# A graph network's edge and node updates: preparation rearranged, and receiver one-hot and edge state of a chunk stacked on 128 partitions, its chunks on two column halves

## The chip, the cores and the metric

The kernel runs on one core of one Trainium2 chip. The metric is device time in microseconds (us). Three executions of the kernel before took 15949.08 us in the median, 15897.7 to 15977.9 us.

## The reference

A graph of 12,500 nodes with 16 features and 400,000 edges with 8 attributes, sorted by receiver (`dst`). First a graph convolution, then a network of encoders, two edge steps and a decoder; every MLP is linear, SiLU, linear with 64 hidden features, and `ln` a layer norm:

```python
h = relu(layer_norm(x))
x = x + segment_sum((h / sqrt(out_deg))[src], dst) / sqrt(in_deg)
n = ln(mlp(relu(layer_norm(x)), node_enc))
e = ln(mlp(edge_attr, edge_enc))
for s in range(2):
    e = e + ln(mlp(concat(e, n[src], n[dst]), edge_blk[s]))
    n = n + ln(mlp(concat(n, segment_sum(e, dst)), node_blk[s]))
return x + mlp(n, dec)
```

## The kernel before, in words

**Work and tiles.** The edges are cut into 391 rounds of 1024 edges. A round is two chunks of 512 edges, c = 0 and c = 1; features of chunk 0 lie on partitions 0 to 63 and those of chunk 1 on 64 to 127, edges along the columns. Because edges are sorted, all receivers of a chunk lie in a window of 64 nodes whose first node is in `base_sb`. One fp32 matmul shows in the trace as two weight loads and two matmuls, since it is done in two passes.

**Stages.** A set-up block normalises x and copies the edge lists to padded arrays (L280 to L390). `edge_lists` makes sender lists, local receiver numbers and degrees in 25 blocks (L673 to L855). `scaled_senders` writes the table of scaled node features, 32 floats a node of which 16 are features, one is 1.0 and the rest 0 (L877 to L916). `first_layer` prepares all weights (centring, biases in three bf16 parts, L1593 to L1634) and then runs 391 rounds, each with the edge encoder and the graph convolution: the gathered sender rows lie beside the encoded edges and are summed by receiver with them. `edge_step` runs the 391 rounds of a message step, twice; in the first (`keep=True`, called step 0 here) the new edge state is stored, in the second (step 1) it is not. Node updates of 13 tiles are woven into the last rounds of each stage.

**One round n of `edge_step`**, by engine; each engine runs its own loop, buffers are four deep and an instruction waits for semaphores.

- SP (it issues DMAs in order): the sender list of round n (L1705); then for round n-2 the local receiver numbers `dlb` (L1714), the two receiver slices `win` (L1717), the edge state `e` (L1720, in step 0 after `new_ok` of round n-6); then the store of `new` of round n-6 (L1699).
- POOL: eight indirect gathers of sender rows (L1747, a *batch* in what follows), after the list of round n has landed and after `pre` of round n-4.
- PE: `sums` and `turn` of round n-3 (L1763, L1772, the latter in step 0 only), the second linear layer of round n-1 (L1782, L1786), then the hidden layer of round n in one accumulator `h_ps`: receiver slices by one-hot (L1798), first weights by edge state (L1800), and four identity matmuls that add the gathered sender rows (L1803), the last of which posts `pre`.
- ACT: square and root for the layer norm (L1825, L1827), SiLU (L1833), with table loads between (L1819).
- DVE: the one-hots `oha` and `ohb` (L1864, L1867), adding the sums into `agg` (L1892), the new edge state (L1900, `new_ok`), the layer norm's scaling (L1875 to L1879).

The lines on which most rests:

```python
pool: landed(pool, list_in, n); wait(pool, pre, n.back(4))
sp:   if keep: wait(sp, new_ok, n.back(4))
      sp.dma_start(e[n.b][:, :], edge_d[...]).then_inc(e_in[n.b], 16)
pe:   nc.tensor.matmul(h_ps[n.half][:, :], win[n.b][:, :], oha[n.half][:, :], start=True, stop=False)
      nc.tensor.matmul(h_ps[n.half][:, :], w_in[:, :], e[n.b][:, :], start=False, stop=False)
dve:  v.scalar_tensor_tensor(new[n.b][:, :], t_ps[:, :], col("g"), e[n.b][:, :], ALU.mult, ALU.add).then_inc(new_ok, 1)
```

`first_layer` has the same form with rows of 32 floats gathered (L1389), the attribute turn (L1425) and the hidden layer (L1418); its gathers wait for `sum_ok` of round n-4 (posted at L1437).

Of the kernel before, what the change touches and what calls it, by code (L numbers as in the profile page):

```python
# [5 lines left out]
ALU = mybir.AluOpType  # L6
ACT = mybir.ActivationFunctionType
# [5 lines left out]
P = 128  # L13
# [15 lines left out]
HI = NODES // P  # L29
LATE = 16  # L30
# [4 lines left out]
XG = 32  # L35
DEG_ROW = XROW + X_DIM
# [133 lines left out]
def gnn_kernel(nc, x, src, dst, edge_attr, w, out):  # L170
    with ExitStack() as ctx:
# [13 lines left out]
        xg_d = dram("sender_x", (NODES, 32))  # L185
# [58 lines left out]
        with ExitStack() as c1:  # L244
# [29 lines left out]
            pad_a = c1.enter_context(nc.sbuf_tensor("pad_a", [P, 8 * 1024], F32))  # L274
            zero_list = [enc_w0, nenc_w0, dec_w0, *w1.values(), *ew0, *nw0]
            with nc.Block() as block:
# [21 lines left out]
                def _(act):  # L298
# [10 lines left out]
                    act.dma_start(attr_d[N_EDGES:, :].rearrange("(p q) c -> p (q c)", p=P),  # L309
                                  pad_a[:, 0:E_DIM * q]).then_inc(s_at, 16)  # L310

                    act.wait_ge(s_var, 1)
                    nc.scalar.activation(rinv[:, :], red[:, :], ACT.Sqrt, bias=eps_c[:, 0:1], scale=1.0 / X_DIM).then_inc(s_dev, 1)
# [3 lines left out]

                    act.wait_ge(s_dst, 48)
# [120 lines left out]
        edge_lists(nc, src_d, dst_d, base_d, local_d, lists_d, base_sb, deg, row_bf, ident, count_sb, load_weights)  # L439
# [233 lines left out]
def edge_lists(nc, src_d, dst_d, base_d, local_d, lists_d, base_sb, deg, row_bf, ident, count_sb, load_weights):  # L673


    with ExitStack() as ctx:
        def sb(name, shape, dt=F32):
# [4 lines left out]
        base_col = sb("base_col", [P, MAX_BLOCKS], I32)  # L682
# [19 lines left out]
        zeros = sb("zeros", [P, P], BF16)  # L702
        t_ps = ctx.enter_context(nc.psum_tensor("el_tps", [P, 512], F32))
        d_ps = ctx.enter_context(nc.psum_tensor("el_dps", [P, 512], F32))
        base_in, base_ok, rows_in, rows_f, digits, digits_ok, tr_done, lists_ok, lists_out, onehots, hist, zero_ok, deg_ok = (
            sem(k) for k in ("base_in", "base_ok", "rows_in", "rows_f", "digits", "digits_ok", "transposed", "lists_ok", "lists_out",
                             "onehots", "hist", "zero_ok", "deg_ok"))
        passed = sem("passed")
# [5 lines left out]
        with nc.Block() as block:  # L714
# [5 lines left out]
            def _(sp):  # L720

                sp.dma_start(base_sb[0:1, :], base_d.rearrange("(a c) -> a c", a=1)).then_inc(base_in, 16)
                for j in range(TILES):
                    sp.dma_start(base_col[j:P:TILES, :], base_d.rearrange("(k c) -> c k", k=MAX_BLOCKS),
                                 allow_slow_non_contiguous=True).then_inc(base_in, 16)
                blocks = load_count(sp, count_sb, "blocks")
# [21 lines left out]
                rows(0)  # L748
                with sp.Fori(1, blocks) as k:
                    rows(k)  # L750
                    store(k - 1)
# [5 lines left out]
            def _(act):  # L757
                def body(k):
                    act.wait_ge(rows_in, k * 32 + 32)
                    if later(k):  # L760
                        act.wait_ge(tr_done, k)
                        act.wait_ge(lists_out, k * 32)
                    nc.scalar.activation(srow_f[:, :], srow[:, :], ACT.Copy)
# [8 lines left out]
                blocks = load_count(act, count_sb, "blocks")  # L772
                act.wait_ge(base_ok, 1)
                body(0)
                with act.Fori(1, blocks) as k:
                    body(k)

            @block.vector
            def _(dve):
# [5 lines left out]
                dve.wait_ge(zero_ok, 3)  # L785
                dve.wait_ge(base_in, 16 * (TILES + 1))
                v.tensor_scalar(base_sb[:, :], base_sb[:, :], LAST_BASE, None, ALU.min)
                v.tensor_scalar(minus_base[:, :], base_col[:, :], float(LAST_BASE), -1.0, ALU.min, ALU.mult).then_inc(base_ok, 1)
# [38 lines left out]
                dve.wait_ge(zero_ok, 4)  # L827

            @block.tensor
            def _(pe):  # L830
                pe.wait_ge(zero_ok, 3)
                nc.tensor.matmul(d_ps[0:NHI, 0:P], zeros[:, 0:NHI], zeros[:, :], start=True, stop=False, skip_group_check=True)

                def body(k):
                    pe.wait_ge(rows_f, k + 1)
                    if later(k):
                        pe.wait_ge(lists_ok, k)
                    nc.tensor.transpose(t_ps[:, 0:P], srow_f[:, :], ident[:, :])
# [39 lines left out]
def scaled_senders(nc, hx, deg, xg_d):  # L878

    with ExitStack() as ctx:  # L880
# [5 lines left out]
        rs, rows = sb("rs", [P, P]), sb("rows", [P, P, 32])  # L886
        dstep, root_ok, zeroed, rows_ok, out_done = (sem(k) for k in ("dve_step", "root_ok", "zeroed", "rows_ok", "rows_out"))
        with nc.Block() as block:
            @block.gpsimd
            def _(pool):  # L890
                nc.gpsimd.memset(rows[:, :, X_DIM:], 0.0).then_inc(zeroed, 1)

            @block.sync
            def _(sp):
                sp.wait_ge(rows_ok, 1)
                sp.dma_start(xg_d.rearrange("(p q) c -> p q c", q=P), rows[0:HI, :, :]).then_inc(out_done, 16)
                sp.wait_ge(out_done, 16)

            @block.vector
            def _(dve):  # L900
                v = nc.vector
                v.tensor_scalar(rs[:, :], deg[:, :], 1.0, None, ALU.max).then_inc(dstep, 1)
                dve.wait_ge(zeroed, 1)
                v.memset(rows[:, :, X_DIM:X_DIM + 1], 1.0)
                dve.wait_ge(root_ok, 1)
                v.reciprocal(rs[:, :], rs[:, :]).then_inc(dstep, 1)
                dve.wait_ge(dstep, 2)
                v.tensor_tensor(rows[:, :, 0:X_DIM], hx[:, :, :],
                                rs[:, :].rearrange("p (r j) -> p r j", j=1).broadcast_to([P, P, X_DIM]),
                                ALU.mult).then_inc(rows_ok, 1)  # L910
# [1036 lines left out]
```

## Time and profile before

| what | us |
|---|---|
| median of three executions | 15949.08 |
| profiled execution, own time | 15955.26 |
| its span, first to last instruction | 15953.5 |
| PE / PE weight load / DVE / ACT / POOL busy, share of span | 66% / 48% / 32% / 34% / 56% |
| preparation, up to the first round | 0 to about 594 |
| first layer, its rounds | about 594 to 5535 |
| edge step 0, its rounds | about 5572 to 10985 |
| edge step 1, its rounds and the last nodes | about 10985 to 15953 |

No engine is busy all the time, so a busy share doesn't name the bound; the waits of POOL, which begins each round, do. "remote" as the releaser of a wait means that the profile finds no instruction that ended just before the wait did.

### The profile page before, as it was taken

Reading aid. Unit: us, or ns where it says so; the run is one execution under the profiler, and the core shown is the slowest. Engines: PE = TensorE matmul, PEld = TensorE weight load, DVE = VectorE, ACT = ScalarE, POOL = GpSimd, SP = SyncE. Lnnn points to the kernel's source line nnn. Section 1 sums busy time; section 2 is a strip of 40 time slices with the busy share of each in tenths; the row PEclk is TensorE's granted clock in tenths of the full one; section 3 lists DMA queues with packets and bytes.
Section 4 is the critical chain, followed back from the end, with each engine's and each line's share of the span. In section 5 each row is a group of like instructions: output and inputs, shape, how many; then the busy total and the mean of one; then the engine's idle time right before and its main releaser. Section 6 shows DMA issues by size and latency. Waiting matters only on the chain. (4 is left out here: it accounts for less than half of the span.)

```text
span 15953.5 us, 218248 instructions
## 1 busy us (share of the span) xinstructions
PE 10529.6 (66%) x65478; PEld 7642.0 (48%) x65478; DVE 5069.2 (32%) x10138; ACT 5405.5 (34%) x8542; POOL 8914.9 (56%) x9489
## 2 busy tenths in 40 slices
PE   5677777777887755666656666665666666666666
PEld 4566666666666633334434444443334443444444
DVE  8522222233333322222323333332222222222223
ACT  0233333333333333333333333333333333333333
POOL 1355565555655555555555555554666666565565
PEclk8655555555555566666767767776666767666777
DMA  2111111111111122222222222222222222222222
GB/s 72 26 35 35 34 35 35 35 40 39 41 40 40 41 67 67 69 69 71 72 69 77 76 75 78 76 76 64 56 55 56 56 55 58 57 57 59 57 58 51
DMA packets 1517674, 886.58 MB, mean 56 GB/s; under 512 B 1048158, under 2 KB 1208559, under 8 KB 1516542
## 3 DMA queue, kind: packets, MB, share of 16 engines
q1 hardware_dynamic: 1118967, 572.55, 13.2%
q0 software_dynamic: 302816, 257.43, 8.2%
q10 hardware_dynamic: 95408, 51.01, 1.2%
q8 instruction: 199, 3.26, 0.1%
q14 instruction: 284, 2.33, 0.0%
HBM read 642.59 MB, written 253.38 MB: 56 GB/s over the span
## 5 line engine op out<-in xcount | busy, mean ns | idle before, releaser
L1747 POOL DMA_INDIRECT edge_blk_g<-sender_part,edge_blk_lst x6256 | 5905.5, 944 | 4469.9 <-issue 1809.5
L1389 POOL DMA_INDIRECT fl_gx<-sender_x,fl_lst x3128 | 2952.9, 944 | 2026.1 <-issue 887.6
L1819 ACT ACT_TABLE_LOAD x1564 | 2006.6, 1283 | 59.3 <-ACTq L953 31.8
L1782 PE MATMUL edge_blk_yps<-b_parts,one_bf 96*128 96x256 bf16 x1564 | 403.6, 352 | 2383.8 <-ACT edge_blk_h L1833 2276.9
L1892 DVE SCALAR_TENSOR_TENSOR agg<-edge_blk_aggps,vecs,agg 64x64 f32 x1564 | 441.7, 282 | 4207.4 <-remote 3961.9
L1786 PE MATMUL edge_blk_yps<-w_edge_blk,edge_blk_h 64*128 64x64 f32 x12512 | 1408.1, 376 | 506.0 <-issue 504.9
L1803 PEld LDWEIGHTS edge_blk_hps<-ident,edge_blk_g 128*128 128x128 f32 x6256 | 1135.4, 246 | 1224.1 <-issue 1215.3
L1825 ACT ACTIVATE edge_blk_sq<-edge_blk_yps 128x512 f32<-128x512 f32 x782 | 466.7, 597 | 3646.9 <-remote 3001.6
L1798 PE MATMUL edge_blk_hps<-edge_blk_oha,edge_blk_win 128*128 128x512 f32 x1564 | 1502.2, 1051 | 206.0 <-issue 188.9
L1786 PEld LDWEIGHTS edge_blk_yps<-w_edge_blk,edge_blk_h 64*128 64x128 f32 x12512 | 1253.8, 280 | 724.4 <-issue 723.6
L1803 PE MATMUL edge_blk_hps<-ident,edge_blk_g 128*128 128x128 f32 x6256 | 1132.7, 325 | 488.7 <-issue 475.5
L1800 PE MATMUL edge_blk_hps<-edge_blk_e,ew 128*128 128x512 f32 x1564 | 1304.9, 923 | 122.1 <-issue 120.6
L1833 ACT ACTIVATE edge_blk_h<-edge_blk_hps,vecs 128x512 f32<-128x512 f32 x782 | 533.4, 682 | 2390.8 <-remote 2122.2
L1875 DVE TENSOR_REDUCE edge_blk_red<-edge_blk_sq 128x8 f32<-128x512 f32 x782 | 535.7, 685 | 2465.3 <-issue 1672.6
L1782 PEld LDWEIGHTS edge_blk_yps<-b_parts,one_bf 96*128 96x128 bf16 x1564 | 104.0, 105 | 2530.1 <-ACT edge_blk_h L1833 2071.7
L1437 PE MATMUL fl_aggps<-fl_ohb,fl_gx 128*96 128x64 f32 x6256 | 1056.2, 358 | 46.6 <-issue 45.6
L1437 PEld LDWEIGHTS fl_aggps<-fl_ohb,fl_gx 128*96 128x96 f32 x6256 | 1055.1, 275 | 57.4 <-issue 56.6
L1484 ACT ACT_TABLE_LOAD x782 | 1003.3, 1283 | 29.6 <-PEq L80 15.8
L1800 PEld LDWEIGHTS edge_blk_hps<-edge_blk_e,ew 128*128 128x128 f32 x1564 | 486.2, 311 | 906.8 <-issue 905.7
L1490 ACT ACTIVATE fl_sq<-fl_yps 128x512 f32<-128x512 f32 x391 | 233.4, 597 | 2008.3 <-remote 1776.9
L1447 PE MATMUL fl_tps<-ident,fl_gx 128*64 128x128 f32 x6256 | 858.6, 422 | 65.5 <-issue 60.2
L1408 PE MATMUL fl_yps<-w_edge_enc,fl_h 64*128 64x64 f32 x6256 | 774.3, 404 | 143.5 <-issue 142.8
(270 smaller groups left out, 12282.0 us busy)
## 6 DMA issues: line engine op xcount, KB each, us to landing
edge_blk_e<-edge_state SPq DMA_DIRECT2D x782, 256.0 KB
edge_state<-fl_e SPq DMA_DIRECT2D x391, 256.0 KB
edge_blk_dlb<-local_dst SPq DMA_DIRECT2D x1564, 64.0 KB
edge_blk_g<-sender_part,edge_blk_lst POOLq DMA_INDIRECT x6256
edge_state<-edge_blk_new SPq DMA_DIRECT2D x391, 256.0 KB
fl_gx<-sender_x,fl_lst POOLq DMA_INDIRECT x3128
edge_blk_win<-receiver_part SPq DMA_DIRECT2D x1564, 16.0 KB
fl_attr<-attr_slots SPq DMA_DIRECT2D x391, 32.0 KB
```

Of the source, the lines that this page charges most:

```text
L1389: pool.indirect_dma_start(out=gx[n.b][:, j % TILES, j // TILES, D:], out_offset=None, in_=xg_d, in_offset=bass.IndirectOffsetOnAxis(ap=lst ...
L1408: ins = nc.tensor.matmul(y_ps[:, c, D * i:D * i + D], h[n.half][q, P * i:P * i + P], w_mid[q, q], start=False, stop=i == TILES - 1)
L1437: ins = nc.tensor.matmul(to, gx[n.b][:, i, c, :], ohb[n.b][:, c * TILES + i, :], start=i == 0, stop=i == TILES - 1)
L1447: ins = nc.tensor.matmul(t_ps[64 * c:64 * c + 64, P * i:P * i + P], gx[n.b][:, i, c, 0:D], ident[:, :], start=True, stop=True)
L1484: nc.scalar.activation(idle[:, k:k + 1], eps_c[:, :], func)
L1747: pool.indirect_dma_start(out=g[n.b][:, i, 64 * c:64 * c + 64], out_offset=None, in_=ps_d, in_offset=bass.IndirectOffsetOnAxis(ap=lst[n.b] ...
L1786: ins = nc.tensor.matmul(y_ps[:, c, D * i:D * i + D], h[n.half][q, P * i:P * i + P], w_mid[q, q], start=False, stop=i == TILES - 1)
L1798: nc.tensor.matmul(h_ps[n.half][:, :], win[n.b][:, :], oha[n.half][:, :], start=True, stop=False)
L1800: nc.tensor.matmul(h_ps[n.half][:, :], w_in[:, :], e[n.b][:, :], start=False, stop=False)
L1803: ins = nc.tensor.matmul(h_ps[n.half][:, P * i:P * i + P], g[n.b][:, i, :], ident[:, :], start=False, stop=i == TILES - 1)
L1819: nc.scalar.activation(idle[:, k:k + 1], eps_c[:, :], func)
L1875: v.tensor_reduce(red[:, :], sq[:, :, :], AX_X, ALU.add).then_inc(red_ok, 1)
```

## The change

**Preparation.** The zeros for the padding of the attributes shrink from 8192 to 600 columns, and ACT issues the gather of `window_base` before its root instead of behind it. In `edge_lists` four element-wise DMAs into `base_col` become one contiguous load into `base_row`, which DVE spreads and PE turns; `agg` is zeroed by ACT there, and no longer by DVE in `first_layer`. The table of senders holds 16 floats a node instead of 32 and is written in two halves; the columns of ones and zeros are set once in the gather buffers by DVE. Before the first round only the weights of the edge encoder are centred; DVE does the other five MLPs in rounds 4, 5 and 7 of the first layer and PE in round 6.

**Both edge steps.** A buffer `eo` of 128 partitions holds for each chunk its edge state on its own 64 partitions and the receiver one-hot on the other 64. The weights `win` hold the first weights on the diagonal blocks and the receiver slices on the off-diagonal ones. Two fp32 matmuls of 128 x 128 by 512 columns become four of 128 x 64 by 256 columns, chunk 0 into partitions 0 to 63 of the accumulator, chunk 1 into 64 to 127. Since a chunk's halves of `eo` lie apart, the edge state is loaded by two DMAs, and the one-hot and the new edge state are each made by two DVE instructions of 64 partitions.

```diff
@@ set-up @@
-            pad_a = c1.enter_context(nc.sbuf_tensor("pad_a", [P, 8 * 1024], F32))
+            pad_a = c1.enter_context(nc.sbuf_tensor("pad_a", [P, E_DIM * pad_q], F32))
@@ edge_lists @@
+                sp.dma_start(base_row[:, :], base_d.rearrange("(k c) -> k c", k=MAX_BLOCKS)).then_inc(base_in, 16)
                 sp.dma_start(base_sb[0:1, :], base_d.rearrange("(a c) -> a c", a=1)).then_inc(base_in, 16)
-                for j in range(TILES):
-                    sp.dma_start(base_col[j:P:TILES, :], base_d.rearrange("(k c) -> c k", k=MAX_BLOCKS),
-                                 allow_slow_non_contiguous=True).then_inc(base_in, 16)
+                nc.scalar.activation(agg[:, :], zero_col[:, 0:1].broadcast_to([P, NODES]), ACT.Copy).then_inc(agg_zero, 1)
@@ scaled_senders @@
-                sp.dma_start(xg_d.rearrange("(p q) c -> p q c", q=P), rows[0:HI, :, :]).then_inc(out_done, 16)
+                for k, q in enumerate(halves):
+                    sp.wait_ge(rows_ok, k + 1)
+                    sp.dma_start(xg_d.rearrange("(p q) c -> p q c", q=P)[:, q, :], rows[0:n_hi, q, :]).then_inc(out_done, 16)
@@ first_layer, gathers and DVE's part of the weights @@
-                            out=gx[n.b][:, j % TILES, j // TILES, D:], out_offset=None, in_=xg_d,
+                            out=gx[n.b][:, j % TILES, j // TILES, D:D + X_DIM], out_offset=None, in_=xg_d,
+                    if n.n == 4:
+                        centre(others)
+                    elif n.n == 5:
+                        centre_bias(others)
...
+                    elif n.n == 7:
+                        dve.wait_ge(s_rows, 2)
...
-                v.memset(agg[:, :], 0.0).then_inc(zeroed, 1)
@@ edge_step, SP @@
-                    sp.dma_start(e[n.b][:, :], edge_d[bass.ds(n.n, 1)].rearrange("a p c -> (a p) c")).then_inc(e_in[n.b], 16)
+                    for c in range(2):
+                        q = slice(64 * c, 64 * c + 64)
+                        sp.dma_start(eo[n.b][q, c, :], edge_d[bass.ds(n.n, 1), q, :].rearrange("a p c -> (a p) c")).then_inc(e_in[n.b], 16)
@@ edge_step, PE @@
-                    nc.tensor.matmul(h_ps[n.half][:, :], win[n.b][:, :], oha[n.half][:, :], start=True, stop=False)
-                    landed(pe, e_in, n)
-                    nc.tensor.matmul(h_ps[n.half][:, :], w_in[:, :], e[n.b][:, :], start=False, stop=False)
+                    landed(pe, e_in, n, 32)
+                    for k in range(0, CHUNK, CHUNK // 2):
+                        for c in range(2):
+                            q = slice(64 * c, 64 * c + 64)
+                            nc.tensor.matmul(h_ps[n.half][q, k:k + CHUNK // 2], win[n.b][:, q], eo[n.b][:, c, k:k + CHUNK // 2],
+                                             start=k == 0, stop=False)
@@ edge_step, DVE @@
-                    wait(dve, pre, n.back(2))
-                    v.tensor_tensor(oha[n.half][:, :], dlb[n.b][:, :], keys[:, WIN:WIN + 1].broadcast_to([P, CHUNK]),
-                                    ALU.is_equal).then_inc(oha_ok, 1)
+                    wait(dve, pre, n.back(4))
+                    for c in range(2):
+                        k = slice(64 - 64 * c, 128 - 64 * c)
+                        ins = v.tensor_tensor(eo[n.b][k, c, :], dlb[n.b][k, :], keys[k, WIN:WIN + 1].broadcast_to([64, CHUNK]), ALU.is_equal)
+                    ins.then_inc(oha_ok, 1)
-                    v.scalar_tensor_tensor(new[n.b][:, :], t_ps[:, :], col("g"), e[n.b][:, :], ALU.mult, ALU.add).then_inc(new_ok, 1)
+                    for c in range(2):
+                        q = slice(64 * c, 64 * c + 64)
+                        ins = v.scalar_tensor_tensor(new[n.b][q, :], t_ps[q, :], col("g")[q, :], eo[n.b][q, c, :], ALU.mult, ALU.add)
+                    ins.then_inc(new_ok, 1)
```

On SP, in a round of step 0 in the steady state, the kernel before has this order from the receiver slices to the store of the new edge state (`edge_state`) and the next list (`tile_lists`); a semaphore's name can be that of an earlier use of it:

```order
L1717 DMA edge_blk_win<-receiver_part 64x64
L1720 ISA [waits fl_oh_ok]
L1720 DMA edge_blk_e<-edge_state 128x512
L1699 ISA [waits fl_oh_ok]
L1699 DMA edge_state<-edge_blk_new 128x512
L1705 ISA [waits fl_e_out1,fl_one_added]
L1705 DMA edge_blk_lst<-tile_lists 128x16
```

and the changed kernel this:

```order
L1771 DMA edge_blk_win<-receiver_part 64x64
L1776 ISA [waits fl_oh_ok]
L1776 DMA edge_blk_eo<-edge_state 64x512
L1776 ISA
L1776 DMA edge_blk_eo<-edge_state 64x512
L1753 ISA [waits fl_oh_ok]
L1753 DMA edge_state<-edge_blk_new 128x512
L1759 ISA [waits fl_e_out1,fl_one_added]
```

The wait for the new edge state stands where it stood; between it and the next list there is one DMA issue more.

On DVE, in the same round, before, from the one-hots to the layer norm of the next:

```order
L1864 TENSOR_TENSOR edge_blk_oha<-edge_blk_dlb,edge_blk_keys 128x512 [waits fl_h_ok,fl_attr_in3]
L1867 TENSOR_TENSOR edge_blk_ohb<-edge_blk_keys,edge_blk_lst 128x512 [waits fl_list_in3]
L1892 SCALAR_TENSOR_TENSOR agg<-edge_blk_aggps,vecs,agg 64x64
L1892 ISA [waits edge_blk0_one_added]
L1892 SCALAR_TENSOR_TENSOR agg<-edge_blk_aggps,vecs,agg 64x64
L1900 SCALAR_TENSOR_TENSOR edge_blk_new<-edge_blk_tps,vecs,edge_blk_e 128x512 [waits fl_vector_rows,fl_e_ok]
L1875 TENSOR_REDUCE edge_blk_red<-edge_blk_sq 128x8 [waits fl_red_ok]
```

and now:

```order
L1925 TENSOR_TENSOR edge_blk_eo<-edge_blk_dlb,edge_blk_keys 64x512
L1928 TENSOR_TENSOR edge_blk_ohb<-edge_blk_keys,edge_blk_lst 128x512 [waits fl_list_in3]
L1953 SCALAR_TENSOR_TENSOR agg<-edge_blk_aggps,vecs,agg 64x64
L1953 ISA [waits edge_blk0_one_added]
L1953 SCALAR_TENSOR_TENSOR agg<-edge_blk_aggps,vecs,agg 64x64
L1963 SCALAR_TENSOR_TENSOR edge_blk_new<-edge_blk_tps,vecs,edge_blk_eo 64x512 [waits fl_e_ok]
L1963 SCALAR_TENSOR_TENSOR edge_blk_new<-edge_blk_tps,vecs,edge_blk_eo 64x512
L1936 TENSOR_REDUCE edge_blk_red<-edge_blk_sq 128x8 [waits fl_red_ok]
```

The first row of the second piece is the later of two one-hots; the new edge state takes two instructions of 64 partitions, one behind the other, ahead of the layer norm.

On PE, before, from the second layer of the round before to the gathered rows:

```order
L1786 MATMUL edge_blk_yps<-w_edge_blk,edge_blk_h 128x64 x8
L1798 MATMUL edge_blk_hps<-edge_blk_oha,edge_blk_win 128x512 [waits fl_sum_ok,fl_g_in1]
L1800 MATMUL edge_blk_hps<-edge_blk_e,ew_0 128x512 [waits fl_const_step]
L1803 MATMUL edge_blk_hps<-ident,edge_blk_g 128x128 [waits fl_e_out1]
L1803 MATMUL edge_blk_hps<-ident,edge_blk_g 128x128 x3
```

and now:

```order
L1842 MATMUL edge_blk_yps<-w_edge_blk,edge_blk_h 128x64 x8
L1858 MATMUL edge_blk_hps<-edge_blk_eo,edge_blk_win 64x256 [waits fl_const_step,fl_sum_ok,fl_g_in1]
L1858 MATMUL edge_blk_hps<-edge_blk_eo,edge_blk_win 64x256 x3
L1862 MATMUL edge_blk_hps<-ident,edge_blk_g 128x128 [waits fl_e_out1]
L1862 MATMUL edge_blk_hps<-ident,edge_blk_g 128x128 x3
```

Two matmuls have become four of half the columns and half the output partitions, and all three waits (receiver slices, one-hot, edge state) stand ahead of the first.

## Rows read from the trace of the kernel before

**Rows 1.** Steps 0, 1: length, busy PE, PEld, DVE, ACT, POOL, clock, DMA share, GB/s.

```profile
5572.00:10985.00 5413.00, 3357.76 (x20005) 2182.42 (x20005) 1664.83 (x3251) 1793.81 (x2791) 2952.58 (x3128) 0.70 0.27 72
10985.00:15953.00 4968.00, 3097.06 (x18467) 1995.21 (x18467) 1363.64 (x2873) 1806.08 (x2806) 2952.94 (x3128) 0.70 0.23 56
```

**Rows 2.** Waits of POOL in step 0, 5576 to 10985 (us in total, times, longest).

```profile
POOL edge_blk_g L1747 <- DMA edge_blk_lst<-tile_lists: 976.2, 103, 58.5
POOL edge_blk_g L1747 <- remote: 503.4, 182, 8.5
```

**Rows 3.** The same in step 1, 10990 to 15900.

```profile
POOL edge_blk_g L1747 <- remote: 815.2, 291, 8.4
POOL edge_blk_g L1747 <- DMA edge_blk_lst<-tile_lists: 64.8, 4, 63.8
```

**Rows 4.** Timeline of a round of step 0 (start, length, instruction, idle before it).

```profile
7008.61 1.05 PE L1803 MATMUL edge_blk_hps<-ident,edge_blk_g 128*128 128x128 f32 x8
7011.63 0.94 POOL L1747 DMA_INDIRECT edge_blk_g<-sender_part,edge_blk_lst  x1 [0.30 <-issue]
7014.74 0.69 ACT L1833 ACTIVATE edge_blk_h<-edge_blk_hps,vecs 128x512 f32<-128x512 f32 x1 [3.52 <-remote]
7015.44 0.94 POOL L1747 DMA_INDIRECT edge_blk_g<-sender_part,edge_blk_lst  x1 [2.87 <-remote]
```

**Rows 5.** Timeline of another place in step 0, 7114 to 7126.

```profile
7114.31 0.70 DVE L1892 SCALAR_TENSOR_TENSOR agg<-edge_blk_aggps,vecs,agg 64x64 f32 x2 [17.36 <-remote]
7115.06 0.75 DVE L1900 SCALAR_TENSOR_TENSOR edge_blk_new<-edge_blk_tps,vecs,edge_blk_e 128x512 f32<-128x512 f32 x1
7115.98 0.35 SPq L1720 DMA_DIRECT2D edge_blk_e<-edge_state  x1
7116.51 0.36 SPq L1699 DMA_DIRECT2D edge_state<-edge_blk_new  x1
7117.70 0.34 SPq L1705 DMA_DIRECT2D edge_blk_lst<-tile_lists  x1
7118.20 0.67 ACT L1833 ACTIVATE edge_blk_h<-edge_blk_hps,vecs 128x512 f32<-128x512 f32 x1
7120.77 0.94 POOL L1747 DMA_INDIRECT edge_blk_g<-sender_part,edge_blk_lst  x1 [8.92 <-DMA edge_blk_lst<-tile_lists]
7124.64 1.05 PE L1803 MATMUL edge_blk_hps<-ident,edge_blk_g 128*128 128x128 f32 x8
7125.73 0.69 ACT L1833 ACTIVATE edge_blk_h<-edge_blk_hps,vecs 128x512 f32<-128x512 f32 x1 [1.08 <-issue]
```

**Rows 6.** The page's groups of the two matmuls (busy us, mean ns).

```profile
L1798 PE MATMUL edge_blk_hps<-edge_blk_oha,edge_blk_win 128*128 128x512 f32 x1564 | 1502.2, 1051 | 206.0 <-issue 188.9
L1800 PE MATMUL edge_blk_hps<-edge_blk_e,ew 128*128 128x512 f32 x1564 | 1304.9, 923 | 122.1 <-issue 120.6
```

**Rows 7.** Set-up: DMA issue (KB, us to landing), busy times 12 to 28.3.

```profile
attr_slots<-pad_a ACTq DMA_DIRECT2D x1, 3372.0 KB, 17.8
12.00:28.30 16.30, 0.00 (x0) 0.00 (x0) 2.23 (x8) 1.28 (x1) 0.65 (x5) 1.00 0.93 373
```

**Rows 8.** Timeline of set-up and the start of `edge_lists`.

```profile
28.33 2.29 DVE L863 TENSOR_REDUCE red_x<-xp 128x128 f32<-128x2048 f32 x1 [13.85 <-DMA xp<-in_x]
62.10 32.35 SPq L724 DMA_DIRECT2D el_base_col<-window_base  x4
100.34 0.29 DVE L804 TENSOR_SCALAR el_s_lo<-el_srow 128x128 int32<-128x128 int32 x1 [0.27 <-DMA el_drow<-dst_slots]
```

**Rows 9.** Timeline from `scaled_senders` to the first layer's rounds.

```profile
553.93 0.29 DVE L1593 TENSOR_REDUCE wmean<-w_edge_enc 128x1 f32<-128x128 f32 x1 [11.86 <-PEq L80]
593.78 0.39 PE L1425 MATMUL fl_atps<-ident,fl_attr 128*64 128x128 f32 x1 [24.72 <-issue]
624.04 0.94 POOL L1389 DMA_INDIRECT fl_gx<-sender_x,fl_lst  x1 [24.55 <-PE fl_aggps L1437]
636.42 0.94 POOL L1389 DMA_INDIRECT fl_gx<-sender_x,fl_lst  x1 [2.69 <-remote]
```

More of the change, by code:

```diff
@@ L670, in _, with edge_lists @@
                         place(t, False)
-def edge_lists(nc, src_d, dst_d, base_d, local_d, lists_d, base_sb, deg, row_bf, ident, count_sb, load_weights):
+def edge_lists(nc, src_d, dst_d, base_d, local_d, lists_d, base_sb, deg, row_bf, ident, count_sb, load_weights, agg):
     with ExitStack() as ctx:
@@ L748, in _ @@
                 rows(0)
+                blocks = load_count(sp, count_sb, "blocks")
                 with sp.Fori(1, blocks) as k:
@@ L1458, in body, with rest_of_weights @@
                         nodes.pe_late(pe, i, j)
+                    elif isinstance(n.m, int):
+                        rest_of_weights(n)
+                def rest_of_weights(n):
+                    if n.n != 6:
+                        return
+                    pe.wait_ge(s_diag, 2)
+                    for k in range(len(VEC)):
+                        if VEC[k] != "edge_enc":
+                            nc.tensor.matmul(n_ps[:, D * k:D * k + D], ones_d[:, :], diag[k][:, :], start=True, stop=True)
+                    for s in range(STEPS):
+                        k = len(VEC) * D if s else 0
+                        nc.tensor.matmul(n_ps[0:XROW + XG, k:k + D], carry[s][:, :], aw_raw[s][:, :], start=True, stop=True)
+                    c = vcol("edge_blk0", "beta")
+                    k = len(VEC) * D + D
+                    nc.tensor.matmul(n_ps[:, k:k + 1], ew0[1][:, :], vecs[:, c:c + 1], start=True, stop=True).then_inc(s_rows, 1)
                 pe.wait_ge(s_ld, weights_landed)
@@ new lines, in centre_bias, with bias_parts @@
+                def centre_bias(names):
+                    for name in names:
+                        c = vcol(name, "b1")
+                        step(v.tensor_tensor(vecs[:, c:c + 1], vecs[:, c:c + 1], vmean[:, c:c + 1], ALU.subtract))
+                        step(v.tensor_scalar(diag[VEC.index(name)][:, :], ident[0:D, 0:D], vecs[0:D, c:c + 1], None, ALU.mult))
+                def bias_parts(name, of):
+                    m = VEC.index(name)
+                    left, part, rest = of, part_bf[:, D * m:D * m + D], rest_b[:, D * m:D * m + D]
+                    for r in range(3):
+                        q = slice(32 * r, 32 * r + 1)
+                        step(v.tensor_copy(part, left))
+                        step(v.tensor_copy(all_b1[q, m, :, :], part[q, :].rearrange("p (j d) -> p j d", j=1).broadcast_to([1, 8, D])))
+                        if r < 2:
+                            step(v.tensor_tensor(rest, left, part, ALU.subtract))
+                        left = rest
@@ new lines, in _ @@
+                for b in range(QUAD):
+                    step(v.memset(gx[b][:, :, :, D + X_DIM:], 0.0))
+                    step(v.memset(gx[b][:, :, :, D + ONE_AT:D + ONE_AT + 1], 1.0))
+                step(v.tensor_copy(keys[:, 0:WIN], row_f[:, 0:WIN]))
+                step(v.memset(ones_d[:, :], 1.0))
+                step(v.memset(one_bf[:, :], 1.0))
+                step(v.memset(all_b1[:, :, :, :], 0.0))
+                dve.wait_ge(s_ld, weights_landed)
+                centre(["edge_enc"])
@@ L1609, in _ @@
-                for s in range(STEPS):
-                    step(v.memset(carry[s][:, :], 0.0))
-                    step(v.tensor_copy(carry[s][:, 0:D], ident[0:D, 0:D]))
-                betas = [vecs[0:D, vcol(name, "beta"):vcol(name, "beta") + 1] for name in EDGE_MLPS]
-                deg_col = slice(DEG_ROW, DEG_ROW + 1)
-                step(v.tensor_tensor(carry[0][:, deg_col], betas[0], betas[1], ALU.add))
-                step(v.tensor_tensor(carry[1][:, deg_col], carry[0][:, deg_col], betas[2], ALU.add))
+                centre_bias(["edge_enc"])
@@ L1623, in _ @@
-                for r in range(3):
-                    step(v.tensor_copy(part, left))
-                    step(v.tensor_copy(all_b1[32 * r:32 * r + 1, :, :, :],
-                                       part[32 * r:32 * r + 1, :].rearrange("p (k j d) -> p k j d", j=1, d=D).broadcast_to([1, len(VEC), 8, D])))
-                    step(v.tensor_tensor(rest_b[:, :], left, part, ALU.subtract))
-                    left = rest_b[:, :]
-                for s in range(STEPS):
-                    step(v.tensor_copy(agg_w[s][:, :], h_ps[0:XROW + XG, D * s:D * s + D]))
@@ L1670, in edge_step @@
         g = many(QUAD, "g", [P, TILES, P])
[L1671 removed]
+        eo = many(QUAD, "eo", [P, 2, CHUNK])
         new = many(QUAD, "new", [P, CHUNK])
```

153 lines of the change are left out of this document (85 added, 68 removed).

## The prediction

> **What bounds the kernel now.** I read the waits of POOL first, since a round begins with its batch of eight gathers, and then the timeline at two kinds of place; the times of the stages come from the busy times by stretch. A batch is eight gathers of 0.94 us, 0.30 us apart [rows 4], 9.62 us. So 391 batches alone are 3761 us of the 5413 us of step 0 and the 4968 us of step 1 [rows 1]. What stands between batches is the bound.
>
> There are two ways in which a batch is followed by the next. In the *quiet* one [rows 4] PE's gathered-row matmuls, whose last posts `pre`, end at 7009.66, while POOL still gathers; the SiLU that waits for `pre` starts only at 7014.74, and POOL's next batch at 7015.44. Both begin over 2 us after the last gather ended (7012.57), with a wait that the profile calls remote: while gathers run, what PE posts is seen late, and is seen when they are over. A quiet round therefore costs 9.62 + 2.87 = 12.49 us, however early in the batch PE is done. Step 1 is nearly all of this kind: 291 remote waits of 2.8 us, 4 for a list [rows 3].
>
> In the other, the *pair*, `pre` of the following round gets through early (7125.69 ends the matmuls, the SiLU starts at 7125.73 [rows 5], because PE had most of its work behind it when the gathers began at 7120.77), so two batches run with only the usual 0.3 us between them. Then POOL waits for the list of senders: 103 such waits, 976.2 us, 9.48 each [rows 2]. A pair is 2 x 9.62 + 0.30 + 9.48 = 29.0 us, two quiet rounds are 25.0: a pair costs 4.0 us more. Step 0 from its first batch is then about 103 x 29.0 + 185 x 12.49 = 5298 us, near the 5413 of its stretch, which has the ends too.
>
> What ends the long wait is a chain on DVE and SP [rows 5]: sums added (7114.31), new edge state (7115.06, 0.75 us), edge state loaded (7115.98), store (7116.51), list (7117.70), gathers at 7120.77. SP works in order and its load waits for the new edge state, so the list is behind both.
>
> **The change part by part, against the profiled execution's 15955.26 us** (6 us above the median, 15949.08).
>
> *Set-up.* The attribute padding falls from 3372 KB [rows 7] to 600/8192 of the columns held, at most 300 KB moved. Up to 28.3 us the DMA engines are 93% busy at 373 GB/s, and DVE's chain starts at 28.33 when x lands [rows 7, 8]. 3.1 MB at 373 GB/s are 8.4 us; I take -7 (0 to -8). The earlier gather of window bases lies beside that chain: 0.
>
> *Base columns.* `edge_lists` issues its element-wise loads at 62.10, they take 32.35 us of issuing, and block 0 starts at 100.34 [rows 8], 5.9 us after their end. Without them the rows are asked for at once, while the copy of the attributes still loads the DMA engines: instead of 38 us some 8 to 14. I take -28 (-24 to -32). The zeroing of `agg` on ACT lies beside 25 blocks that DVE sets: 0 (+10 if ACT then makes a block late).
>
> *Sender table.* DVE stands idle 11.86 us before 553.93 while the table is written [rows 9]; half the bytes, the first half of them early: -7 (-3 to -9).
>
> *Weights.* The first round's first matmul starts at 593.78, 39.85 us behind the start of preparation [rows 9]. Of that about 10 stay. But POOL gathers four rounds ahead meanwhile, and then waits 24.55 us to 624.04; where it would wait 2.69 anyway [rows 9], at most 21.9 us can be gained, and the first rounds now fall into one unbroken run of gathers, in which PE's posts are late. I take -14 (-5 to -22). The five other MLPs come back as DVE steps in rounds 4, 5 and 7; DVE's idle time in a round covers most: +5 (0 to +15). Together preparation gives -51 us (-20 to -72).
>
> *Rows of 64 instead of 128 bytes in the first layer.* The nearest rows: POOL waits 2.69 us after a batch of 128-byte rows [rows 9] and 2.87 after one of 256 bytes [rows 4]. The halving that is left should give at most half of that 0.18: 0.09 x 391 = -35; I take -30 (0 to -70, the latter with the full 0.18). The Trainium skill, "DMA: Bandwidth & Descriptors", Specifications, puts 512 B as the least transfer for line rate, with a read-modify-write below; by it a row of 64 B would land no sooner than one of 128 B, and this term would be 0 and the sum 30 us higher. The two rows above differ below 512 B, if only by 0.18 us.
>
> *The hidden layer on two column halves.* Two matmuls cost 1051 + 923 ns in each of two passes [rows 6], 3.9 us a round; if the halves overlap, some 1.9 us go. In a quiet round that moves `pre` from 7009.66 to about 7007.8, and the waiters still start after 7012.57: 0, in the first layer (untouched), in step 1 and in the quiet rounds of step 0 (-10 to +10 each). It can count only in what makes and ends pairs.
>
> *Two DMAs for the edge state, two instructions for the new one.* In a quiet round both lie inside the batch: 0. In a pair they lie on the chain above: the second 64-partition instruction has the same 512 columns, +0.75 us; a second issue on SP costs what lies between load and store, 7115.98 to 7116.51, +0.53. +1.28 x 103 pairs = +132 us (bounds +80, if the issue hides, to +200, if pairs are 150). The split one-hot adds an instruction ahead of the next sums, hidden by the first batch of the pair; without that cover it would add its 0.7 us to a pair again.
>
> *Number of pairs.* A pair now costs 4.0 + 1.28 = 5.3 us more than two quiet rounds. Two things move their number p. For more: POOL starts 1.28 us later, PE is done up to 1.9 us sooner, so `pre` of the following round gets through more often. For fewer: PE issues eight weight loads and eight matmul passes in the place of four and four, and what PE posts after many of its instructions under gathers is held. With p = 105, about as now, step 0 changes by 105 x 5.3 - 103 x 4.0 = +144 us.
>
> **Sum:** -51 - 30 + 144 = +63: 15955 + 63 = 16,018, less the 6 us to the median about **16,012 us**. Almost no change, since what preparation gains is given back by longer pairs.
>
> **The rivals.**
>
> *Pairs end sooner (faster).* For: the greater number of PE instructions ahead of `pre`; step 1, without the chain over the new edge state, is nearly all quiet [rows 3]. Against: PE's head start grows. With 60 pairs step 0 changes by 60 x 5.3 - 412 = -94, the kernel by -175: 15,774; with 33, one for each twelve rounds of a loop, by -237 and -318: 15,631. It is faster than now from p below about 77 on.
>
> *Pairs go on (slower).* The same mechanism with the other sign, on POOL's wait for the list: for it speaks that a later start of POOL and a shorter hidden layer both put more of PE's work ahead of the gathers, as in [rows 5]. With 150 pairs: 150 x 5.3 - 412 = +383, the kernel +302, 16,250; with all 195: 16,490. It is slower by more than the measurement's doubt from 108 on.
>
> *The halves don't overlap.* Four matmuls of two passes, each half as long as now, one behind another, are 3.9 us as before, and PE has eight instructions more. The Trainium skill, "TensorE: Matmul & The Clock Gate", Part 3, lets matmuls into separate column groups run at once; "TensorEngine Tiling (Array Packing)", Key Properties, has the engine drained where the mode changes, which happens around the hidden layer each round. No wider stacked fp32 matmul stands in this trace. Then PE has no head start and pairs may fall to some 85: 85 x 5.3 - 412 = +38, the kernel about 15,910.
>
> **How the numbers follow.** A measurement tells about 0.5% (80 us) from no change: faster is below 15,869, slower above 16,029. Chances: pairs about as now (80 to 125), the forecast, 0.40, its own range 15,880 to 16,120, half of it within the bound, half above; sooner ended 0.34, of which 0.28 faster; going on 0.18, all slower; no overlap 0.08, a quarter each faster and slower. Faster 0.30, same 0.30, slower 0.40. For the range I cut the outer half of the two far cases: below at 45 pairs, 412 - 239 = 173 and 81 of preparation less, 15,700; above at 155, 16,280.
>
> **What would show it right or wrong.** Block 0 should start near 65 us instead of 100.34, and the first round about 75 us sooner than 593.78. The stacked matmuls should show two rows starting together and some 1.9 us a round. In a quiet round POOL should still idle near 2.87 us. In step 0 the count of list waits is p, and each should be near 10.8 us instead of 9.48. The prediction is wrong where p leaves 80 to 125, where the quiet idle changes, or where the first layer's rounds, whose instructions don't change otherwise, gain or lose over 70 us.

## The result and the profile after

The changed kernel takes 16,159.91 us in the median of ten executions (16,001.89 to 16,217.6), the kernel before 15,951.83 us beside it. The ratio is 1.0119, with a 95% interval of 1.0088 to 1.015: slower by 1.2%. The profiled execution of the changed kernel took 16,243.02 us, 83 us above its median, so its sizes are at the upper end.

By stages, from the first gathers that the two traces show:

| stretch | before, us | after, us | difference |
|---|---|---|---|
| start to POOL's fifth batch of the first layer | 624.0 | 595.7 | -28.4 |
| from there to the first gather of step 0 | 4951.9 | 4951.6 | 0 |
| first gather of step 0 to first gather of step 1 | 5415.3 | 5675.6 | +260 |
| first gather of step 1 to the end | 4962.3 | 5018.3 | +56 |
| sum | 15953.5 | 16241.2 | +288 |

Most of the loss is in step 0. POOL's waits there, after (us in total, times, longest), to be held against [rows 2]:

```profile
POOL edge_blk_g L1803 <- DMA edge_blk_lst<-tile_lists: 1438.2, 143, 58.7
POOL edge_blk_g L1803 <- remote: 321.6, 120, 8.4
POOL edge_blk_g L1803 <- PE edge_blk_hps L1862: 14.6, 1, 14.6
```

Waits for the list went from 103 to 143 and from 976 to 1438 us, the short remote ones from 182 to 120. More rounds run as pairs, that is, two batches with no wait between them and then a wait for the list. One list wait of each kernel is the step's first, 58.5 and 58.7 us; without it they are 9.0 us each before and 9.7 after. In step 1 the picture is nearly the old one [rows 3]:

```profile
POOL edge_blk_g L1803 <- remote: 930.5, 327, 8.6
POOL edge_blk_g L1803 <- DMA edge_blk_lst<-tile_lists: 65.4, 6, 63.8
POOL edge_blk_g L1803 <- PE edge_blk_hps L1862: 175.1, 36, 7.1
```

[rows 3] lacks the third of these lines:

```profile
POOL edge_blk_g L1747 <- PE edge_blk_hps L1803: 238.7, 66, 5.9
```

Without the list, POOL waits 1053.9 us in 357 waits before and 1105.6 us in 363 after: 52 of the 56 us are there.

A pair in step 0, after, by its timeline (start, length, instruction, idle before it); it answers to [rows 5]:

```profile
7090.44 0.70 DVE L1953 SCALAR_TENSOR_TENSOR agg<-edge_blk_aggps,vecs,agg 64x64 f32 x2 [18.29 <-remote]
7091.18 1.51 DVE L1963 SCALAR_TENSOR_TENSOR edge_blk_new<-edge_blk_tps,vecs,edge_blk_eo 64x512 f32<-64x512 f32 x2
7092.85 1.12 SPq L1776 DMA_DIRECT2D edge_blk_eo<-edge_state  x2
7094.16 0.44 SPq L1753 DMA_DIRECT2D edge_state<-edge_blk_new  x1
7094.88 0.34 SPq L1759 DMA_DIRECT2D edge_blk_lst<-tile_lists  x1
7097.25 1.08 PE L1858 MATMUL edge_blk_hps<-edge_blk_eo,edge_blk_win 128*64 128x256 f32 x8
7098.13 0.94 POOL L1803 DMA_INDIRECT edge_blk_g<-sender_part,edge_blk_lst  x1 [11.25 <-DMA edge_blk_lst<-tile_lists]
7098.27 1.16 PE L1862 MATMUL edge_blk_hps<-ident,edge_blk_g 128*128 128x128 f32 x8
```

From the sums to the gathers the chain takes 7.69 us (7090.44 to 7098.13), 6.46 before: +1.23. The new edge state is 1.51 us of two instructions instead of 0.75, and from the first load to the store 1.31 us pass instead of 0.53. From the store to the list it is 0.72 instead of 1.19 us, which gives 0.47 back, and from the list to the gathers 3.25 instead of 3.07. And PE is further ahead: the gathered-row matmuls end 1.3 us after POOL's gathers begin, where they ended 4.9 us after them.

The two matmul groups of the hidden layer on the page after (busy us, mean ns), beside [rows 6], and the gathered rows' group before:

```profile
L1858 PE MATMUL edge_blk_hps<-edge_blk_eo,edge_blk_win 128*64 128x256 f32 x6256 | 1681.1, 604 | 743.7 <-issue 690.4
L1862 PE MATMUL edge_blk_hps<-ident,edge_blk_g 128*128 128x128 f32 x6256 | 1494.9, 403 | 414.6 <-issue 409.5
L1803 PE MATMUL edge_blk_hps<-ident,edge_blk_g 128*128 128x128 f32 x6256 | 1132.7, 325 | 488.7 <-issue 475.5
```

In the pair shown the eight passes are over in 1.08 us and begin in twos: two at 7097.25, two at 7097.52, two at 7097.74 and two at 7097.95, each two done in about 0.4 us. The column halves do overlap. The Trainium skill, "TensorE: Matmul & The Clock Gate", Part 3, has matmuls into separate column groups run at once; the row agrees, 128 x 64 by 256 columns.

The steps' busy times and granted clock, after, answering to [rows 1]:

```profile
5543.00:11216.00 5673.00, 3204.64 (x21569) 2212.15 (x21569) 2258.18 (x4033) 1787.18 (x2791) 2959.66 (x3128) 0.63 0.26 69
11216.00:16241.00 5025.00, 2932.14 (x20031) 2047.53 (x20031) 1668.08 (x3264) 1811.97 (x2806) 2960.82 (x3128) 0.63 0.23 56
```

PE's busy time in step 0 fell only from 3358 to 3205 us, and its granted clock from 0.70 to 0.63. Over both steps the hidden layer's own matmuls fell from 2807 to 1681 us, but the gathered rows' matmuls, which were not changed, rose from 1133 to 1495 us.

Preparation after, by its timeline:

```profile
26.34 2.29 DVE L879 TENSOR_REDUCE red_x<-xp 128x128 f32<-128x2048 f32 x1 [18.24 <-DMA xp<-in_x]
60.12 0.54 SPq L728 DMA_DIRECT2D base_sb<-window_base  x1
80.45 0.21 DVE L797 TENSOR_SCALAR el_base_f<-el_base_row 31x128 f32<-31x128 int32 x1 [19.20 <-DMA base_sb<-window_base]
81.17 0.22 DVE L815 TENSOR_SCALAR el_s_lo<-el_srow 128x128 int32<-128x128 int32 x1
525.99 0.17 DVE L1674 MEMSET fl_gx<- 128x128 f32 x1 [4.98 <-PEq L82]
536.33 0.39 PE L1438 MATMUL fl_atps<-ident,fl_attr 128*64 128x128 f32 x1 [3.18 <-DVEq L1691]
544.20 0.42 PE L1438 MATMUL fl_atps<-ident,fl_attr 128*64 128x128 f32 x1
574.98 0.28 DVE L1559 COPY fl_attr_t<-fl_atps 64x128 f32<-64x128 f32 x1 [35.14 <-remote]
595.68 0.94 POOL L1402 DMA_INDIRECT fl_gx<-sender_x,fl_lst  x1 [26.11 <-PE fl_aggps L1450]
```

The first round's matmul comes 57 us sooner than before (536.33, [rows 9]: 593.78), POOL's fifth batch only 28. In between DVE waits 35.14 us for a remote release, up to 574.98: PE had done the matmul it needs at 544.62, and the fourth batch ended at 569.57 (595.68 - 26.11).

### The profile page after: what moved, and what is told of

Same layout as the page of the kernel before. It is cut to its first block and busy times, and to the rows that moved or that the text cites. A ratio compares the mean times of both kernels' runs of the same rounds, so it can differ in the third digit from the quotient of the medians.

```text
span 16241.2 us, 228723 instructions
## 1 busy us (share of the span) xinstructions
PE 10204.6 (63%) x68607; PEld 7719.6 (48%) x68607; DVE 5956.1 (37%) x11363; ACT 5417.0 (33%) x8544; POOL 8927.2 (55%) x9488
## 5 line engine op out<-in xcount | busy, mean ns | idle before, releaser
L1858 PE MATMUL edge_blk_hps<-edge_blk_eo,edge_blk_win 128*64 128x256 f32 x6256 | 1681.1, 604 | 743.7 <-issue 690.4
L1862 PE MATMUL edge_blk_hps<-ident,edge_blk_g 128*128 128x128 f32 x6256 | 1494.9, 403 | 414.6 <-issue 409.5
L1862 PEld LDWEIGHTS edge_blk_hps<-ident,edge_blk_g 128*128 128x128 f32 x6256 | 1276.8, 297 | 1005.9 <-issue 1000.7
L1858 PEld LDWEIGHTS edge_blk_hps<-edge_blk_eo,edge_blk_win 128*64 128x64 f32 x6256 | 637.0, 201 | 1359.0 <-issue 1278.4
L1925 DVE TENSOR_TENSOR edge_blk_eo<-edge_blk_dlb,edge_blk_keys 64x512 f32<-64x512 bf16 x1564 | 1072.6, 686 | 123.5 <-issue 59.6
L1559 DVE COPY fl_attr_t<-fl_atps 64x128 f32<-64x128 f32 x391 | 110.5, 283 | 2281.7 <-remote 2073.6
```

The source lines that it names most:

```text
L1858: nc.tensor.matmul(h_ps[n.half][q, k:k + CHUNK // 2], win[n.b][:, q], eo[n.b][:, c, k:k + CHUNK // 2], start=k == 0, stop=False)
L1862: ins = nc.tensor.matmul(h_ps[n.half][:, P * i:P * i + P], g[n.b][:, i, :], ident[:, :], start=False, stop=i == TILES - 1)
L1925: ins = v.tensor_tensor(eo[n.b][k, c, :], dlb[n.b][k, :], keys[k, WIN:WIN + 1].broadcast_to([64, CHUNK]), ALU.is_equal)
```

## The experiments

They ran in four groups, each on one chip; beside each group ran the kernel before, at 15,930 (e1 to e4), 15,785 (e5 to e8), 15,793 (e9, e10) and 15,941 us (e11, e12). Kernels of different groups are therefore compared by their ratio to it.

**Preparation alone, steps alone** (e1_prep_only, e2_steps_only). The edit exchanges one whole function:

```diff
-def edge_step(...)   # as changed
+def edge_step(...)   # as before            (e1; e2 is the kernel before with the changed edge_step)
```

> The changed preparation with both edge steps as before. Theory (the loss is all in the steps): about 26 us less than before, near 15,925 us, and about 103 waits for a list in step 0, as before. Rival (the preparation shifts the phase in which step 0 begins, and so makes the pairs): 16,050 us or more and some 140 list waits.

> Preparation as before with both changed edge steps. Theory (the steps lose what the whole loses, and the preparation's gain comes on top): about 235 us above before, near 16,185 us, some 140 list waits in step 0. Rival (steps and preparation only lose together): within 80 us of before.

Measured: 15,899 us, ratio 0.9971 (0.9943 to 0.9999), and 16,163 us, ratio 1.013 (1.0068 to 1.0192). POOL's waits for the list in step 0, of e1 and then of e2:

```profile
POOL edge_blk_g L1802 <- DMA edge_blk_lst<-tile_lists: 1000.4, 107, 58.3
```

```profile
POOL edge_blk_g L1748 <- DMA edge_blk_lst<-tile_lists: 1205.1, 125, 58.9
```

The preparation gains what its trace shows and leaves the pairs as they were; the steps lose by themselves. The rival, that both lose only together, is out. e2 has fewer list waits than expected (125 for 140) and the whole change 143: their number differs between kernels with the same steps.

**The chain alone, on the kernel before** (e3_chain_on_before), and its halves (e6_two_instructions, e7_two_loads). No stacking: hidden layer and one-hots are the old ones.

```diff
-sp.dma_start(e[n.b][:, :], edge_d[...]).then_inc(e_in[n.b], 16)
+for c in range(2):                                             # e3, e7
+    q = slice(64 * c, 64 * c + 64)
+    sp.dma_start(e[n.b][q, :], edge_d[bass.ds(n.n, 1), q, :]...).then_inc(e_in[n.b], 16)
...
-landed(pe, e_in, n)
+landed(pe, e_in, n, 32)                                        # e3, e7
...
-v.scalar_tensor_tensor(new[n.b][:, :], t_ps[:, :], ...).then_inc(new_ok, 1)
+for c in range(2):                                             # e3, e6
+    q = slice(64 * c, 64 * c + 64)
+    ins = v.scalar_tensor_tensor(new[n.b][q, :], t_ps[q, :], ...)
+ins.then_inc(new_ok, 1)
```

> The kernel before with only the two edge-state loads and the two instructions for the new edge state, the hidden layer and one-hots as before. Theory A (the longer chain costs 1.1 to 1.3 us a pair and leaves their number): about 103 pairs, +120 us, near 16,070. Theory B (POOL's later start lets more posts through and makes the additional pairs): 135 pairs or more, +250 us or more, near 16,200. Theory C (the chain is hidden): within 50 us of before.

> The kernel before with the new edge state made by two instructions of 64 partitions, all else as before. Theory (0.75 us more on the chain ahead of the list; the number of pairs grows with the chain's length): 115 to 135 pairs, +150 to +250 us, near 16,130. Rival (only the second load matters): within 60 us of before.

> The kernel before with the edge state loaded by two DMAs of 64 partitions, all else as before. Theory: 0.53 us more on the chain, +80 to +200 us, of it about 30 in step 1, near 16,080. Rival (the issue hides, only the DVE half of the chain counts): within 60 us of before, step 0 unchanged.

Measured: e3 16,307 us, ratio 1.0199 (1.0144 to 1.0255); e6 16,084 beside 15,785, ratio 1.0203 (1.0155 to 1.0252); e7 16,001, ratio 1.0132 (1.0089 to 1.0175). The list waits in step 0, of e3, e6 and e7:

```profile
POOL edge_blk_g L1749 <- DMA edge_blk_lst<-tile_lists: 1566.6, 151, 59.3
```

```profile
POOL edge_blk_g L1747 <- DMA edge_blk_lst<-tile_lists: 1329.3, 136, 58.9
```

```profile
POOL edge_blk_g L1749 <- DMA edge_blk_lst<-tile_lists: 1316.2, 140, 58.2
```

Theory B holds in its numbers: a chain longer by an estimated 0.5 to 1.3 us cost 1.3 to 2%, and 33 (e6), 37 (e7) and 48 (e3) list waits came to the 103 before (107 in e1). Either half does it: e6 lost 298 us, where 150 to 250 were expected, and e7 216, where 80 to 200 were. Both together cost no more time than e6 alone, so the loss doesn't grow in step with the chain. That the longer chain makes pairs is shown; that it does so through POOL's later start, as theory B has it, is not tested by itself. The chain alone loses more than the whole change (1.0199 for 1.0119, e2 1.013), so the stacked layer isn't needed to make the pairs; if anything it takes some back, with intervals that overlap.

In step 1 the chain over the new edge state is missing, so the other costs show there. From its first to its last batch it takes, in traces of one chip, 4884.6 us in e1 (old steps) and 4922.6 in e3 (second load), 4945.3 in e2 and 4935.2 in e4 (both stacked). On the next chip it is 4856.6 in e6, which has no change there, and 4859.5 in e7 with the second load, which was expected to cost some 30. So the second load cost 3 us on one chip and 38 on another, in one trace of each.

**The list no longer behind the new edge state** (e4_load_later with the changed steps, e5_later_oldsteps with the changed preparation and the old steps):

```diff
 def body(n, i=None, j=None):     # SP
     indices(n)
-    operands(n.back(2))          # dlb, win, and the edge state after new_ok
-    store(n.back(6))
+    operands(n.back(2))          # dlb and win alone
+    state(n.back(3))             # the edge state after new_ok; e5 loads e, e4 the halves of eo
+    store(n.back(7))
...                              # the last rounds after the loop in the same order
```

> The changed kernel, with the edge state's loads one round later in SP's order and the store one round later too, so that the next list no longer stands behind the newest edge state. Theory (the pairs' cost is the wait for the list behind the new edge state): list waits in step 0 fall from 142 to under 20, step 0 comes to some 4,950 us as step 1 does, and the whole to about 15,550. Rival (POOL would wait for the hidden layer's last matmuls just as long): 16,100 us or more with the wait under another name.

> The changed preparation, both steps as before (no stacking), with edge state and store one round later in SP's order as in e4_load_later. Theory (once the list no longer waits for the new edge state, the stacked layer is worth nothing, as all its gain lies under the gathers, and its second load costs step 1 some 45 us): near 15,530 us, 50 to 80 us less than e4. Rival (the stacked layer saves PE time that counts once the pairs are gone): 15,650 or more.

Measured: e4 15,598 us, ratio 0.9769 (0.9722 to 0.9816); e5 15,357 beside 15,785, ratio 0.9729 (0.9689 to 0.9768). POOL's waits in step 0 of e4, then of e5:

```profile
POOL edge_blk_g L1810 <- remote: 929.9, 333, 8.2
POOL edge_blk_g L1810 <- PE edge_blk_hps L1869: 198.5, 43, 11.4
POOL edge_blk_g L1810 <- DMA edge_blk_lst<-tile_lists: 69.2, 8, 59.4
```

```profile
POOL edge_blk_g L1809 <- remote: 771.2, 286, 8.1
POOL edge_blk_g L1809 <- PE edge_blk_hps L1865: 274.9, 73, 8.1
POOL edge_blk_g L1809 <- DMA edge_blk_lst<-tile_lists: 61.5, 7, 59.6
```

The pairs are gone, and with them more than the whole loss: both beat the kernel before by over 2%. This settles the cause: the wait for the list behind the newest edge state is what pairs cost. (The edit moves the load and the store together, and which of the two moves counts for how much was not separated.) Between the two, the stacked layer now shows no gain, rather 0.4% of loss, inside the intervals.

**The first gathers in pieces** (e8_gathers_held):

```diff
 wait(pool, sum_ok, n.back(4))                    # POOL, first layer
+if isinstance(n.m, int) and n.m == 0:
+    wait(pool, t_ok, n.back(1))
```

> The changed kernel, where POOL's batches 1 to 3 of the first layer wait until the round before them is normalised, so that the first four batches are no longer one run. Theory (what PE posts in the unbroken run is held, and eats the gain of the shorter preparation): the 35 us wait of DVE for a remote release at 540 us goes, and POOL's batch 4 starts near 576 us instead of 595.7. Rival (the first four rounds simply need that long): 595 us or later.

Measured, in a single execution of 16,003 us: the fifth batch begins at 584.4 us, eleven us sooner than 595.7. The longest of DVE's remote waits, the one at that place:

```profile
DVE fl_attr_t L1561 <- remote: 14.6, 1, 14.6
```

The 35 us wait became 14.6, so the unbroken run did eat part of the preparation's gain; but less came back than the 20 us expected, as POOL now stands idle itself ahead of the second and the fourth batch (8.79 and 6.73 us).

**A pause in each batch** (e9_pause_oldsteps, e10_pause_stacked), **in every second** (e11_half_the_pauses, e12_half_stacked). The pause is a memset on POOL; e9 and e11 stand on e5, e10 and e12 on e4.

```diff
+wait(pool, rest_ok, n.back(1))                   # POOL, both steps; e11, e12: for the last pause
...
 for j in range(8):
+    if j == 4:                                   # e11, e12: if j == 4 and n.b % 2 == 0
+        nc.gpsimd.memset(rest[:, :], 0.0).then_inc(rest_ok, 1)
     pool.indirect_dma_start(...)
```

> e5_later_oldsteps, and POOL sets a scratch tile of 128 x 1536 (about 1.4 us) between the fourth and the fifth gather of each batch in both steps. Theory (what PE posts is held while gathers run on, and a pause lets it through): the idle time between batches falls from 2.7 to 0.3 us in most rounds, a round from 12.4 to about 11.8 us, both steps together by some 400 us against e5. Rival (the 2.7 us are a fixed latency from the last gather, or PE's own chain): the pause only adds, 13.8 us a round, +1,100 us.

> e4_load_later with the same pause. Theory, if the pause lets posts through: PE's time in a round counts then, and the stacked layer with its 1.2 us less on PE is as fast as e9 or up to 300 us faster. If the pause only adds: 1,100 us above e4, as e9 above e5. Rival to both (the stacked layer's additional instructions count against it as they did in e4 against e5): 150 us or more slower than e9.

> e5_later_oldsteps with the pause of e9 in every second batch only. In e9 short and 2.6 us waits alternated nearly throughout. Theory (a pause lets the posts of that batch through, and the batch behind it is held whether it pauses or not): the alternation stays, and half of the pauses' 1.27 us are saved, some 490 us: a ratio to before near 0.94. Rival (the alternation is not the pauses' doing): a ratio of 0.97 as in e5 and e9, waits of 2.7 us in most rounds again.

> e4_load_later with the pause in every second batch only. Theory (the stacked layer saves PE 1.9 us a round, but its instructions and the lower clock that e4 and e10 show take that back): 0.5 to 1.5% slower than e11, as e10 was against e9. Rival (with posts let through, PE's time is the bound and the stacked layer gains): 0.5% or more faster than e11.

Measured, as ratios: e9 0.9712 (0.9675 to 0.9749), e10 0.9821 (0.9781 to 0.9861), e11 0.9881 (0.9864 to 0.9897), e12 0.9954 (0.9937 to 0.997). POOL's waits in step 0 of e9, then in step 1 of e11:

```profile
POOL edge_blk_g L1814 <- remote: 301.4, 122, 3.5
POOL edge_blk_g L1814 <- PE edge_blk_hps L1870: 189.1, 74, 6.4
```

```profile
POOL edge_blk_g L1817 <- PE edge_blk_hps L1873: 684.0, 167, 9.7
POOL edge_blk_g L1817 <- remote: 155.4, 43, 5.1
```

The pauses of e9, on its page:

```profile
L1813 POOL MEMSET edge_blk_rest<- 128x1536 f32 x782 | 1091.8, 1396 | 0.3
```

With the pause, POOL waits for PE or a remote release 196 times in step 0 of e9, where it is 359 times in e5, as in many rounds the next batch follows at once: a pause does let PE's posts through, and the 2.7 us are no fixed latency. But the time stays that of e5: these waits fall from 1046 to 490 us, 556 less, and the pauses of step 0, 391 of 1.40 us, take 546 back. e11's theory (a ratio near 0.94) fell. Nearly half of step 1's rounds still have no wait (210 waits in e11, 196 in e9), but the waits grew from 2.3 to 4.0 us in the mean (447.9 us in all in e9, 839.4 in e11), and 167 of e11's end with a matmul of PE, 37 of e9's. That PE had used the other pauses too would fit this; it was not tested. The stacked layer is slower in both comparisons, by 1.0% (15,507 and 15,349 us) and 0.8% (15,875 and 15,749): it doesn't gain even where posts get through. Step 1 by itself, first to last batch, says the same: 4893.7 us in e10 and 4846.2 in e9, 5039.9 in e12 and 4974.8 in e11.

## Why the prediction was right or wrong

The time, 16,160 us, lies in the range, and it lies there by the rival *pairs go on*, not by the forecast of 16,012.

- **Number of pairs: the step that failed.** It was set at 105, "about as now". 143 list waits show it. The argument that was weighed and left, a longer chain that starts POOL later and so makes more pairs, is the one that e3, e6 and e7 agree with; the argument for fewer, PE's additional instructions, shows at most in the 26 waits between e3 (151) and e2 (125).
- **What a pair costs.** The chain's +1.28 us came near the pair shown (+1.23), partly by luck: the second load took 0.78 us where 0.53 was set, and 0.47 came back between store and list, which the sum didn't have. And the mean of 9.48 us held the step's first wait of 58.5 us; without it a list wait took 9.0, and after 9.7, only +0.7 on average, as 24 of the 142 waits after are below 7 us, while 100 lie between 10 and 12. The rule 5.3 p - 412 gives +346 us for 143 pairs; step 0 lost 260.
- **Base columns** were mis-sized: -28 forecast. Block 0 starts at 81.17 instead of 100.34, -19, of which 2 are the set-up's. The two small loads that are left, issued at 59.80 and 60.12, have landed only at 80.45. Beside them runs the copy of the attributes, issued at 35.90 and 42.8 us long; that it holds them up is likely, not tested.
- **Set-up** -2 us (28.33 to 26.34), forecast -7. The bytes went as forecast (9.97 MB moved before DVE's chain starts, 6.89 after), but the DMA engines stand still already 3 us ahead of its start (in order us, busy PE, PEld, DVE, ACT, POOL, clock, DMA share, GB/s):

```profile
23.00:26.30 3.30, 0.00 (x0) 0.00 (x0) 0.00 (x0) 0.00 (x0) 0.00 (x0) 1.00 0.00 0
```

DVE's wait, which the profile puts down to x, is at its end not one for their throughput; what ends it stays open.

- **Sender table** -9 by the step from block 0 to the first gather, forecast -7.
- **Weights**: forecast -14 and +5, measured 0. The part that was seen, that the first rounds fall into one run of gathers, takes all of it: the idle time of POOL grew from 24.55 to 26.11 us, and where the run is broken up (e8), eleven us come back.
- **Rows of 64 bytes**: forecast -30, measured none in time. POOL's waits in the first layer, after:

```profile
POOL fl_gx L1402 <- PE fl_aggps L1450: 733.7, 233, 9.2
POOL fl_gx L1402 <- remote: 350.7, 147, 2.9
```

They are 2.85 us each, 2.90 before, and the stage is as long as before to 0.3 us. On one chip it takes 4891.7 us in e5 with rows of 64 bytes and 4891.9 in e6 with 128 (on another it differs by 20 us between e1 and e4, both with 64). The step from 128 to 64 bytes gives nothing that shows; whether the 0.18 us between 128 and 256 bytes is one of size stays open. By the rule of the Trainium skill, "DMA: Bandwidth & Descriptors", Specifications, the term was 0; the trace agrees with it.

- **The hidden layer** overlaps as said, two passes at a time, and the rival without overlap is out. That it is worth 0 in quiet rounds (-10 to +10 a stage) missed: step 1, nearly all quiet, lost 56 us.
- **Step 1** is longer with the stacked steps in every two traces of one chip: by 61 us (e2) and 51 (e4) against e1, by 22 (e8 against e5), 47 (e10 against e9) and 65 (e12 against e11). So the loss is not only that the profiled execution was a slow one. Of the second load, e7 shows 3 us of it and e3 38; how the rest divides stays open.

Net: -28 in preparation and the first layer, +260 and +56 in the steps, where -81 and +144 had been forecast.

## What to carry to other kernels

Where one queue issues both what paces the loop and a load that waits for the newest result, anything that lengthens the way to that result can cost more than its length, for it can change how often the pacing item is late at all; price both, and ask first whether the load can be issued one round later (here 2.3 to 2.7% below the kernel before in e4 and e5, of which preparation is 0.3%). A mean wait is read without its longest one. And work taken out ahead of a loop is worth only what the next wait leaves: here 57 us of an earlier first round became 28.

## What the runs showed of the hardware

In two kinds of place other engines saw what PE had posted only after POOL's last gather: in the quiet round of [rows 4] PE is done at 7009.66, the gathers at 7012.57, and the SiLU begins at 7014.74; in the preparation after, PE is done at 544.62, the gathers at 569.57, and DVE goes on at 574.98. In a pair a post got through while gathers ran (PE at 7125.69, the SiLU at 7125.73 [rows 5]). With a pause of 1.40 us in the batch POOL waited for PE or a remote release 196 times in step 0 instead of 359 (e9, e5). What holds the posts no run shows.

Every kernel with the stacked layer shows a lower granted clock of TensorE over its span: 0.611 (after), 0.615 (e2), 0.611 (e4), 0.610 (e10), 0.609 (e12), against 0.654 (before), 0.655 (e1), 0.662 (e5), 0.655 (e9) and 0.646 (e11). These are means over stretches at the two levels, 1.2 and 2.4 GHz. PE is busy for a smaller share of step 0 (3205 of 5673 us, before 3358 of 5413), and its other rows are longer in the mean: a pass of the gathered-row matmul took 403 ns in the mean of the page, 325 before. It goes with the 0.4 to 1.0% that the stacked layer loses in e4, e10 and e12, but whether the clock, the additional instructions or the split ones on DVE cost them was not separated.
